# Another order of the stages of a software-pipelined decoder layer, on all four compute engines

## The chip, the cores and the metric

The kernel runs on one core of a Trainium2 chip. The metric is the device time of one execution in microseconds (us); runs before the change are given as a median of three. The profile is of one execution of its own. The core has four compute engines with a queue of instructions each: TensorE (PE; its weight loads are listed as PEld), VectorE (DVE), ScalarE (ACT) and GpSimd (POOL). SyncE (SP) only issues transfers here. Each queue runs in order, and engines meet by semaphores.

## The reference, cut to what matters

The input x has 4 batches of 256 tokens with 128 features. An entry part (a linear attention that sums over the four batches at each position, then a cross attention, each with a residual and a layer norm) gives the x of the layers below. Then six layers follow, each a windowed attention and a gated feed-forward, and a last residual and layer norm.

```
for i in range(6):
    x = attn_layer(shift_tokens(x), Wqkv[i], q_scale[i], k_scale[i], Wo[i]) + x
    x = ffn_layer(shift_tokens(x), ln_g[i], ln_b[i], W1[i], b1[i], W2[i], b2[i]) + x

attn_layer: q, k, v = split(x @ Wqkv)               # 16 heads of 64
            q, k = rotary(l2norm(q) * qs), rotary(l2norm(k) * ksc)
            sim = 8 * q k^T in windows of 32, looking back one window, masked
            out = softmax(sim) @ v, heads joined, @ Wo
ffn_layer:  xn = layernorm(x) * g + bln
            a, gate = split(xn @ W1 + b1)           # 341 each
            return a * gelu(gate) @ W2 + b2
```

## The kernel before, in words

Layers and batches make 24 passes of 256 tokens, numbered s = 4 * layer + batch. Passes of one layer don't depend on each other; pass s needs the x that pass s - 4 left. Everything is f32, and x lies in SBUF throughout.

One pass is cut into stages, each a function that takes the pass and a part number:

- `project` 0 to 11 (line 692): x times 512 columns of Wqkv for 128 tokens. Parts 0 to 7 give q and k, 8 to 11 give v.
- `square` (894, ScalarE) squares a projected part, `sums` (1016, VectorE) adds the squares per head, `rotate` (1040, 1044, VectorE) multiplies with the rotary tables into `rope` and `rope_b`, and `combine` (1183, GpSimd) adds these two. For the first pass of a layer `rotate` 0 also makes the tables (1027).
- `norms` (1052 to 1066, VectorE) makes the reciprocal square roots of all the sums of a pass in 13 small operations, after `sums` 7. `normalise` 0 to 7 (1191, GpSimd) multiplies them in.
- `turn` 0 to 7 (699) transposes q and k, `keep_turned` (911, ScalarE) copies the result to SBUF; `keep_v` (903, ScalarE) copies v.
- `scores` 0 to 3 (710, 717): a mask product and 64 small products. `lower` (1074, 1078, VectorE) subtracts the row maximum, `expose` (918, ScalarE) takes the exp, `turn_probs` (733) transposes, `keep_probs` (924, ScalarE) copies.
- `weigh` 0 to 3 (750): probabilities times v. `evacuate` (1084, 1089, VectorE) divides by the sum. `turn_o` 0 to 3 (761) transposes, `keep_o` (931, ScalarE) copies, `out` 0 and 1 (774) multiply with Wo, `add_attention` (1095, 1096, VectorE) adds to x.
- Layer norm: `center` (781), `square_x` (939, 940, ScalarE), `variance` (787), `keep_var` (1100, VectorE), `root` (1196, GpSimd), `spread` (795), `norm_x` (1107, VectorE), `scale_x` (949, ScalarE).
- Feed-forward: `gates`, `values`, `third` (802: two gate chunks, two value chunks, the third chunk of both), `gelu` (957) and `gelu_third` (963, and 964, an exp on one element that loads exp's table again) on ScalarE, `hidden` (1123) and `hidden_third` (1114) on VectorE, `contract` (830), `add_feed` (1133, 1134, VectorE).

The order is written out by hand. Each engine has a function `step(i)`, run for i from 0 to 26, that lists its stages with a lag: `go(stage, i, lag, part)` runs the stage for pass i - lag, if there is one. So a step holds stages of three or four passes: projections of one pass beside scores of the pass before it and the feed-forward of the one before that. Only the order of these calls and their lags set what is queued behind what; the waits inside the stages are by pass and part, and stay valid in another order.

Eight PSUM banks are shared out: two `front` banks for projections and turns, one each for `scores` and `turned`, two for `weighed`, two `back` banks for everything from `turn_o` to `contract`. The lists `FRONT` and `BACK` (219 to 224) name the users of the front and back banks in TensorE's order; the users take the two banks in turn, and `front_bank` and `back_bank` make each user wait until the reader of the bank's last user is done. So the order also decides which read a matmul has to wait for.

SyncE issues the weights of the next layer as their last reader finishes, and three copies per pass of v to `v_late`, moved by 32 rows.

Of the kernel before, what the change touches and what calls it, by code (L numbers as in the profile page):

```python
# [51 lines left out]
def build(nc, a, out):  # L52
    ctx = ExitStack()
    with ctx:
# [134 lines left out]
        def live(s):  # L189

            return type(s) is tuple or 0 <= s < PASSES
# [11 lines left out]
        def go(stage, i, lag, *which):  # L203

            s = plus(i, -lag)
            if live(s):
                stage(s, *which)
# [7 lines left out]
        def window(side, u):  # L215

            return 4 * (u // 2) + 2 * side + u % 2

        FRONT = [("project", 0, 1), ("turn", 7, 2), ("project", 1, 1), ("project", 2, 1), ("project", 3, 1),
               ("project", 4, 1), ("project", 5, 1), ("project", 6, 1), ("project", 7, 1), ("project", 8, 1),  # L220
               ("project", 9, 1), ("project", 10, 1), ("project", 11, 1), ("turn", 0, 1), ("turn", 1, 1),
               ("turn", 2, 1), ("turn", 3, 1), ("turn", 4, 1), ("turn", 5, 1), ("turn", 6, 1)]
        BACK = [("turn_o", 1, 3), ("turn_o", 2, 3), ("out", 0, 3), ("turn_o", 3, 3), ("center", 0, 3),
               ("gates", 0, 3), ("values", 0, 3), ("third", 0, 3), ("contract", 0, 3), ("turn_o", 0, 2)]
        LAST_LAG = 3

        def front_of(name, n):
            return [u[:2] for u in FRONT].index((name, n)) % 2

        def back_of(name, n):  # L230
            return [u[:2] for u in BACK].index((name, n)) % 2

# [413 lines left out]
        def _(pe):  # L646
            mm = nc.tensor.matmul

            def front_bank(name, n, s):

                bank, user, j, p = before(FRONT, 2, name, n, s)
                if user == "project" and j < 8:
# [178 lines left out]
                last.then_inc(s_ffo, 1)  # L831

            def step(i):
                go(project, i, 1, 0)
                go(turn, i, 2, 7)
                go(weigh, i, 3, 3)
                go(scores, i, 2, 0)
                go(project, i, 1, 1)
                go(turn_o, i, 3, 1)
                go(project, i, 1, 2)  # L840
                go(scores, i, 2, 1)
                go(turn_o, i, 3, 2)
                go(out, i, 3, 0)
                go(project, i, 1, 3)
                go(turn_o, i, 3, 3)
                go(project, i, 1, 4)
                go(scores, i, 2, 2)
                go(out, i, 3, 1)
                go(project, i, 1, 5)
                go(project, i, 1, 6)  # L850
                go(turn_probs, i, 2, 0)
                go(center, i, 3)
                go(scores, i, 2, 3)
                go(variance, i, 3)
                go(project, i, 1, 7)
                go(weigh, i, 2, 0)
                go(spread, i, 3)
                go(project, i, 1, 8)
                go(turn_probs, i, 2, 1)
                go(gates, i, 3)  # L860
                go(project, i, 1, 9)
                go(project, i, 1, 10)
                go(values, i, 3)
                go(turn_probs, i, 2, 2)
                go(third, i, 3)
                go(project, i, 1, 11)
                go(turn, i, 1, 0)
                go(weigh, i, 2, 1)
                go(turn, i, 1, 1)
                go(turn, i, 1, 2)  # L870
                go(turn_probs, i, 2, 3)
                go(weigh, i, 2, 2)
                go(turn, i, 1, 3)
                go(turn, i, 1, 4)
                go(contract, i, 3)
                go(turn, i, 1, 5)
                go(turn_o, i, 2, 0)
                go(turn, i, 1, 6)

            entry_tensor(pe)  # L880
            pe.wait_ge(s_const, C_LOADS)
# [5 lines left out]
        def _(act):  # L887
# [76 lines left out]
                fn(warm[:, :], warm[:, :], ACT.Exp, scale=0.0)  # L964

            def step(i):
                go(square, i, 1, 2)
                go(keep_o, i, 3, 2)
                go(square, i, 1, 3)
                go(expose, i, 2, 0)  # L970
                go(keep_o, i, 3, 3)
                go(square, i, 1, 4)
                go(expose, i, 2, 1)
                go(square, i, 1, 5)
                go(square, i, 1, 6)
                go(square_x, i, 3)
                go(keep_probs, i, 2, 0)
                go(square, i, 1, 7)
                go(scale_x, i, 3)
                go(expose, i, 2, 2)  # L980
                go(keep_probs, i, 2, 1)
                go(keep_v, i, 1, 8)
                go(expose, i, 2, 3)
                go(gelu, i, 3)
                go(keep_v, i, 1, 9)
                go(keep_v, i, 1, 10)
                go(keep_probs, i, 2, 2)
                go(keep_v, i, 1, 11)
                go(keep_turned, i, 1, 0)
                go(keep_turned, i, 1, 1)  # L990
                go(keep_turned, i, 1, 2)
                go(gelu_third, i, 3)
                go(keep_turned, i, 1, 3)
                go(keep_turned, i, 1, 4)
                go(keep_probs, i, 2, 3)
                go(keep_turned, i, 1, 5)
                go(keep_turned, i, 1, 6)
                go(square, i, 0, 0)
                go(keep_turned, i, 1, 7)
                go(square, i, 0, 1)  # L1000
                go(keep_o, i, 2, 0)
                go(keep_o, i, 2, 1)

            entry_scalar(act)
            act.wait_ge(s_zero, ZEROED)
# [4 lines left out]
        def _(dve):  # L1010
# [124 lines left out]
                    op0=ALU.add, op1=ALU.add).then_inc(s_x2, 1)  # L1135

            def step(i):
                go(rotate, i, 1, 6)
                go(sums, i, 1, 7)
                go(norm_x, i, 3)  # L1140
                go(rotate, i, 1, 7)
                go(lower, i, 2, 3)
                go(norms, i, 1)
                go(evacuate, i, 2, 0)
                go(evacuate, i, 2, 1)
                go(hidden, i, 3)
                go(hidden_third, i, 3)
                go(evacuate, i, 2, 2)
                go(rotate, i, 0, 0)
                go(sums, i, 0, 0)  # L1150
                go(add_feed, i, 3)
                go(lower, i, 1, 0)
                go(evacuate, i, 2, 3)
                go(rotate, i, 0, 1)
                go(sums, i, 0, 1)
                go(rotate, i, 0, 2)
                go(sums, i, 0, 2)
                go(lower, i, 1, 1)
                go(sums, i, 0, 3)
                go(rotate, i, 0, 3)  # L1160
                go(sums, i, 0, 4)
                go(rotate, i, 0, 4)
                go(add_attention, i, 2)
                go(lower, i, 1, 2)
                go(rotate, i, 0, 5)
                go(sums, i, 0, 5)
                go(sums, i, 0, 6)
                go(keep_var, i, 2)

            entry_vector(dve)  # L1170
            dve.wait_ge(s_const, C_LOADS)
# [3 lines left out]
        @block.gpsimd  # L1175
        def _(pool):
            tt = nc.gpsimd.tensor_tensor

            def combine(s, n):
                c, t = divmod(n, 2)  # L1180
                ch = rope[:, t, c * CH:(c + 1) * CH]
                pool.wait_ge(s_rmul, at(8, s, n))
                tt(ch, ch, rope_b[:, n % 4, :], ALU.add).then_inc(s_radd, 1)  # L1183

            def normalise(s, n):
                c, t = divmod(n, 2)
                if n == 0:
                    pool.wait_ge(s_rn, at(NORM_STEPS, s, NORM_STEPS - 1))
                pool.wait_ge(s_radd, at(8, s, n))
                ch3 = rope[:, t, c * CH:(c + 1) * CH].rearrange("p (h e) -> p h e", e=DH)  # L1190
                tt(ch3, ch3, rnorm[:, t, c * HC:(c + 1) * HC].unsqueeze(2).broadcast_to([P, HC, DH]),  # L1191
                   ALU.mult).then_inc(s_rope, 1)

            def root(s):
                pool.wait_ge(s_var, at(1, s, 0))
                tt(rstd[:, :], var[:, :], minus_half[:, 0:NT], ALU.pow).then_inc(s_rstd, 1)  # L1196

            def step(i):
                go(combine, i, 2, 7)
                go(normalise, i, 2, 0)  # L1200
                go(normalise, i, 2, 1)
                go(normalise, i, 2, 2)
                go(normalise, i, 2, 3)
                go(normalise, i, 2, 4)
                go(normalise, i, 2, 5)
                go(normalise, i, 2, 6)
                go(normalise, i, 2, 7)
                go(combine, i, 1, 0)
                go(combine, i, 1, 1)
                go(combine, i, 1, 2)  # L1210
                go(combine, i, 1, 3)
                go(root, i, 3)
                go(combine, i, 1, 4)
                go(combine, i, 1, 5)
                go(combine, i, 1, 6)

            entry_gpsimd(pool)
            run(step, lambda g: final_gpsimd(pool, g))
# [72 lines left out]
```

## Time and profile before

| what | value |
|---|---|
| median of 3 runs | 1047.37 us (1042.13 to 1049.05) |
| the profiled execution, its own time | 1043.53 us |
| its span, first to last instruction | 1041.6 us |
| PE busy | 935.0 us (90%) |
| DVE busy | 765.7 us (74%) |
| ACT busy | 554.2 us (53%) |
| POOL busy | 461.1 us (44%) |
| mean granted TensorE clock | 0.970 of full speed |

Busy time is the union of an engine's instructions, over the whole span. Shares of the span mix the entry (to about 72 us), the filling of the pipeline, the repeating steps, and the draining at the end, so the steps have to be read by themselves.

### The profile page before, as it was taken

The page shows a single profiled execution, that of the slowest core. Times are in us where ns is not written, and L with a number is a line of the kernel's source. Part 1 is how long each engine was busy: PE and PEld are TensorE (multiplying, and loading weights), DVE is VectorE, ACT ScalarE, POOL GpSimd, SP SyncE. Part 2 cuts the span into 40 slices and gives each one's busy share as a digit, 9 for nine tenths or more (in the row PEclk, how much of TensorE's full clock was granted, in tenths as well). Part 3 has the DMA queues.
Part 4 walks back from the last instruction along what each step waited for, and adds up shares of the span by engine and source line. Part 5 has one row for each costly group of instructions (what it writes and reads, how often), then busy time and mean ns, then how long its engine had stood idle before and what let it go on. Part 6 is the DMA issues. An engine that isn't in the chain of part 4 may idle for free.

```text
span 1041.6 us, 36229 instructions
## 1 busy us (share of the span) xinstructions
PE 935.0 (90%) x15696; PEld 650.8 (62%) x15792; DVE 765.7 (74%) x1553; ACT 554.2 (53%) x1017; POOL 461.1 (44%) x420
## 2 busy tenths in 40 slices
PE   5777799999999999999899999999999999999774
PEld 3452466666666666666667666666666766666653
DVE  4545877887797797797688788779779878768322
ACT  1124446646646655655655665664665565566430
POOL 0016445545544544553544654554554455355100
PEclk9878999999999999999999999999999999999985
DMA  6001001301202201202202211210211111111000
GB/s 195 1 0 36 14 27 54 87 4 38 79 3 64 79 2 55 64 16 60 68 2 58 60 39 47 58 39 23 59 44 52 49 39 45 37 38 31 9 1 21
DMA packets 26893, 44.19 MB, mean 42 GB/s; under 512 B 4432, under 2 KB 15248, under 8 KB 26736
## 3 DMA queue, kind: packets, MB, share of 16 engines
q1 hardware_dynamic: 26736, 41.87, 14.0%
q8 instruction: 126, 2.06, 0.8%
q14 instruction: 31, 0.25, 0.1%
HBM read 18.97 MB, written 0.52 MB: 19 GB/s over the span
## 4 chain that ended last, share of the span: by engine, by line
PE 68%; DVE 18%; issue 7%; POOL 4%; ACT 2%; DMA 1%; SPq 1%; POOLq 0%; DVEq 0%
PE front L692 16%; PE scores L717 10%; PE front L699 9%; PE back L774 8%; PE weighed L750 7%; PE back L761 4%; POOL rope L1191 3%; PE back L830 3%; DVE rope L1040 2%; DVE rope_b L1044 2%; PE turned L733 2%; DVE ssq_c L1052 2%; DVE probs L1078 2%; DVE rnorm L1066 2%; DVE rn_tmp L1062 2%
## 5 line engine op out<-in xcount | busy, mean ns | idle before, releaser
L1183 POOL TENSOR_TENSOR rope<-rope,rope_b 128x512 f32<-128x512 f32 x192 | 241.5, 1273 | 259.7 <-DVE rope_b L1044 259.7
L692 PE MATMUL front<-wqkv,xk 128*128 128x512 f32 x576 | 301.9, 621 | 9.4 <-DVE rope_b L1044 9.3
L894 ACT ACTIVATE sq<-front 128x512 f32<-128x512 f32 x192 | 115.6, 602 | 254.9 <-PE front L692 254.9
L1191 POOL TENSOR_TENSOR rope<-rope,rnorm 128x512 f32<-128x512 f32 x192 | 195.7, 1057 | 71.7 <-DVE rnorm L1066 71.7
L1040 DVE TENSOR_TENSOR rope<-front,rot 128x512 f32<-128x512 f32 x192 | 131.0, 682 | 99.2 <-ACT sq L894 82.9
L692 PEld LDWEIGHTS front<-wqkv,xk 128*128 128x128 f32 x576 | 99.7, 194 | 55.9 <-issue 22.2
L717 PE MATMUL scores<-qk_t 64*32 64x64 f32 (+1 forms) x6144 | 107.0, 215 | 29.8 <-issue 21.5
L1016 DVE TENSOR_REDUCE ssq<-sq 128x8 f32<-128x512 f32 x192 | 128.0, 677 | 4.6 <-ACT sq L894 4.5
L1044 DVE TENSOR_TENSOR rope_b<-front,rot 128x512 f32<-128x512 f32 x192 | 130.5, 680 | 0.0
L911 ACT COPY qk_t<-front 128x512 f32<-128x512 f32 x192 | 109.9, 584 | 38.5 <-PE front L699 33.3
L699 PE MATMUL front<-ident,rope 128*128 128x128 f32 x768 | 116.4, 280 | 8.2 <-POOL rope L1191 5.8
L699 PEld LDWEIGHTS front<-ident,rope 128*128 128x128 f32 x768 | 84.6, 141 | 54.7 <-POOL rope L1191 33.8
L717 PEld LDWEIGHTS scores<-qk_t 64*32 64x32 f32 x6144 | 90.5, 107 | 37.9 <-issue 37.9
L774 PE MATMUL back<-o_t,wo 128*128 128x256 f32 x384 | 93.3, 386 | 0.7 <-ACT o_t L931 0.7
L802 PE MATMUL back<-xg,w 128*128 128x256 f32 (+1 forms) x288 | 78.9, 399 | 15.2 <-ACT gate L957 13.4
L1196 POOL TENSOR_TENSOR rstd<-var,minus_half 128x2 f32<-128x2 f32 x24 | 17.0, 707 | 156.1 <-DVE var L1100 156.1
L750 PEld LDWEIGHTS weighed<-v_late,probs_t 64*32 64x32 f32 x3072 | 65.5, 105 | 30.3 <-issue 30.2
L750 PE MATMUL weighed<-v,probs_t 64*32 64x65 f32 x3072 | 82.2, 225 | 0.0
L750 PE MATMUL weighed<-v_late,probs_t 64*32 64x65 f32 x3072 | 81.2, 224 | 0.5 <-issue 0.5
L774 PEld LDWEIGHTS back<-o_t,wo 128*128 128x128 f32 x384 | 69.1, 190 | 10.4 <-ACT o_t L931 0.9
L931 ACT COPY o_t<-back 128x512 f32<-128x512 f32 x96 | 53.8, 586 | 36.7 <-PE back L761 36.7
L802 PEld LDWEIGHTS back<-xg,w 128*128 128x128 f32 (+1 forms) x288 | 48.4, 181 | 39.7 <-ACT gate L957 18.9
(173 smaller groups left out, 1288.9 us busy)
## 6 DMA issues: line engine op xcount, KB each, us to landing
v_late<-v SPq DMA_DIRECT2D x48, 390.0 KB
wqkv<-in_wqkv SPq DMA_DIRECT2D x36, 256.0 KB, 2.7
v_late<-v SPq DMA_DIRECT2D x24, 130.0 KB
wo<-in_wo SPq DMA_DIRECT2D x6, 512.0 KB, 3.9
w<-in_w SPq DMA_DIRECT2D x6, 341.0 KB, 5.6
w<-in_w SPq DMA_DIRECT2D x6, 192.0 KB, 2.8
qk_scale<-in_qk_scale SPq DMA_DIRECT2D x6, 128.0 KB, 4.4
o_t<-in_x_nb SPq DMA_DIRECT2D x1, 512.0 KB, 3.5
```

Of the source, the lines that this page charges most:

```text
L692: mm(bank[:, :], xk[:, b, t * P:(t + 1) * P], wqkv[:, c * CH:(c + 1) * CH], start=True, stop=True).then_inc(s_proj, 1)
L699: last = nc.tensor.transpose(bank[:, j * P:(j + 1) * P], rope[:, t, c * CH + j * P:c * CH + (j + 1) * P], ident[:, :])
L717: last = mm(PS[32 * u:32 * u + 32, hh * KW + KW - n:hh * KW + KW], qk_t[r:r + 64, 0, hh, w * WIN:(w + 1) * WIN], qk_t[r:r + 64, 1, hh, lo: ...
L750: last = mm(PO[32 * u:32 * u + 32, side, j * VW:(j + 1) * VW], probs_t[r:r + 64, g * GH + j, 32 * u:32 * u + 32], keys, start=True, stop=T ...
L774: last = mm(bank[:, 0:N], wo[:, c, :], o_t[:, c, :], start=(c == 0), stop=(c == 7), skip_group_check=True)
L802: return mm(bank[0:m, col:col + N], w1[:, w0:w0 + m], xg[:, :], start=True, stop=True, skip_group_check=True)
L894: fn(sq[:, n % 4, :], PF[front_of("project", n)][:, :], ACT.Square).then_inc(s_sq, 1)
L1016: nc.vector.tensor_reduce(ssq[:, t, c * HC:(c + 1) * HC], sq[:, n % 4, :].rearrange("p (h e) -> p h e", e=DH), AX.X, ALU.add).then_inc(s_s ...
L1040: tt(a3, x3, ta.broadcast_to([P, HC, DH]), ALU.mult)
L1044: tt(b4, x4, tb4.broadcast_to([P, HC, 2, DH // 2]), ALU.mult).then_inc(s_rmul, 1)
L1183: tt(ch, ch, rope_b[:, n % 4, :], ALU.add).then_inc(s_radd, 1)
L1191: tt(ch3, ch3, rnorm[:, t, c * HC:(c + 1) * HC].unsqueeze(2).broadcast_to([P, HC, DH]), ALU.mult).then_inc(s_rope, 1)
```

## The change

The four compute engines get another `step` function: the same stages, each once per step, in another order, and some with another lag (the stage then belongs to another pass at that place). `FRONT` and `BACK` follow TensorE's new order. SyncE's `step` and all stages stay as they are. Among the moves: projections 0, 1 and 2 of a pass stand at the end of the step before (lag 0 in place of 1); `turn` 7, `weigh` 3, `turn_o` 1 and 2 and `scores` 0 move to the end of a step; both parts of `out` stand ahead of `scores` 2; `third` comes ahead of `values`; on VectorE `keep_var` and `lower` 2 stand directly ahead of `norms`, and `norm_x` behind them; on GpSimd `root` stands last, followed in the next step by `combine` 5, and `combine` 6 and 7 stand between the `normalise` calls; on ScalarE `scale_x`, `keep_v` 11, `expose` 3, `keep_turned` 0 and `gelu` follow one another, and `gelu_third` is last.

```diff
@@ -216,12 +216,12 @@
 
     return 4 * (u // 2) + 2 * side + u % 2
 
-FRONT = [("project", 0, 1), ("turn", 7, 2), ("project", 1, 1), ("project", 2, 1), ("project", 3, 1),
-       ("project", 4, 1), ("project", 5, 1), ("project", 6, 1), ("project", 7, 1), ("project", 8, 1),
-       ("project", 9, 1), ("project", 10, 1), ("project", 11, 1), ("turn", 0, 1), ("turn", 1, 1),
-       ("turn", 2, 1), ("turn", 3, 1), ("turn", 4, 1), ("turn", 5, 1), ("turn", 6, 1)]
-BACK = [("turn_o", 1, 3), ("turn_o", 2, 3), ("out", 0, 3), ("turn_o", 3, 3), ("center", 0, 3),
-       ("gates", 0, 3), ("values", 0, 3), ("third", 0, 3), ("contract", 0, 3), ("turn_o", 0, 2)]
+FRONT = [("project", 3, 1), ("project", 4, 1), ("project", 5, 1), ("project", 6, 1), ("project", 7, 1),
+       ("project", 8, 1), ("project", 9, 1), ("project", 10, 1), ("project", 11, 1), ("turn", 0, 1),
+       ("turn", 1, 1), ("turn", 2, 1), ("turn", 3, 1), ("turn", 4, 1), ("project", 0, 0),
+       ("turn", 5, 1), ("turn", 6, 1), ("project", 1, 0), ("turn", 7, 1), ("project", 2, 0)]
+BACK = [("turn_o", 3, 3), ("out", 0, 3), ("center", 0, 3), ("gates", 0, 3), ("third", 0, 3),
+       ("values", 0, 3), ("contract", 0, 3), ("turn_o", 0, 2), ("turn_o", 1, 2), ("turn_o", 2, 2)]
 LAST_LAG = 3
 
 def front_of(name, n):
...
@@ -831,51 +831,51 @@
 last.then_inc(s_ffo, 1)
 
     def step(i):
-go(project, i, 1, 0)
-go(turn, i, 2, 7)
-go(weigh, i, 3, 3)
-go(scores, i, 2, 0)
-go(project, i, 1, 1)
-go(turn_o, i, 3, 1)
-go(project, i, 1, 2)
+go(project, i, 1, 3)
+go(project, i, 1, 4)
+go(turn_o, i, 3, 3)
 go(scores, i, 2, 1)
-go(turn_o, i, 3, 2)
+go(project, i, 1, 5)
 go(out, i, 3, 0)
-go(project, i, 1, 3)
-go(turn_o, i, 3, 3)
-go(project, i, 1, 4)
+go(project, i, 1, 6)
+go(out, i, 3, 1)
+go(project, i, 1, 7)
 go(scores, i, 2, 2)
-go(out, i, 3, 1)
-go(project, i, 1, 5)
-go(project, i, 1, 6)
+go(center, i, 3)
 go(turn_probs, i, 2, 0)
-go(center, i, 3)
-go(scores, i, 2, 3)
+go(project, i, 1, 8)
 go(variance, i, 3)
-go(project, i, 1, 7)
-go(weigh, i, 2, 0)
-go(spread, i, 3)
-go(project, i, 1, 8)
 go(turn_probs, i, 2, 1)
-go(gates, i, 3)
 go(project, i, 1, 9)
 go(project, i, 1, 10)
-go(values, i, 3)
+go(spread, i, 3)
+go(scores, i, 2, 3)
+go(project, i, 1, 11)
+go(weigh, i, 2, 0)
+go(turn, i, 1, 0)
+go(gates, i, 3)
+go(third, i, 3)
+go(turn, i, 1, 1)
 go(turn_probs, i, 2, 2)
-go(third, i, 3)
-go(project, i, 1, 11)
-go(turn, i, 1, 0)
+go(turn, i, 1, 2)
 go(weigh, i, 2, 1)
-go(turn, i, 1, 1)
-go(turn, i, 1, 2)
-go(turn_probs, i, 2, 3)
-go(weigh, i, 2, 2)
 go(turn, i, 1, 3)
 go(turn, i, 1, 4)
+go(values, i, 3)
+go(project, i, 0, 0)
+go(turn_probs, i, 2, 3)
+go(turn, i, 1, 5)
+go(weigh, i, 2, 2)
 go(contract, i, 3)
-go(turn, i, 1, 5)
+go(turn, i, 1, 6)
+go(project, i, 0, 1)
 go(turn_o, i, 2, 0)
-go(turn, i, 1, 6)
+go(turn, i, 1, 7)
+go(weigh, i, 2, 3)
+go(turn_o, i, 2, 1)
+go(project, i, 0, 2)
+go(scores, i, 1, 0)
+go(turn_o, i, 2, 2)
 
     entry_tensor(pe)
     pe.wait_ge(s_const, C_LOADS)
...
@@ -964,42 +964,42 @@
 fn(warm[:, :], warm[:, :], ACT.Exp, scale=0.0)
 
     def step(i):
+go(square, i, 1, 0)
+go(keep_turned, i, 2, 5)
+go(keep_probs, i, 3, 3)
+go(keep_turned, i, 2, 6)
+go(square, i, 1, 1)
+go(keep_turned, i, 2, 7)
+go(keep_o, i, 3, 0)
+go(keep_o, i, 3, 1)
 go(square, i, 1, 2)
+go(square, i, 1, 3)
+go(square, i, 1, 4)
 go(keep_o, i, 3, 2)
-go(square, i, 1, 3)
-go(expose, i, 2, 0)
 go(keep_o, i, 3, 3)
-go(square, i, 1, 4)
-go(expose, i, 2, 1)
 go(square, i, 1, 5)
 go(square, i, 1, 6)
+go(expose, i, 2, 0)
+go(square, i, 1, 7)
+go(expose, i, 2, 1)
 go(square_x, i, 3)
 go(keep_probs, i, 2, 0)
-go(square, i, 1, 7)
-go(scale_x, i, 3)
+go(keep_v, i, 1, 8)
+go(keep_v, i, 1, 9)
+go(keep_v, i, 1, 10)
 go(expose, i, 2, 2)
 go(keep_probs, i, 2, 1)
-go(keep_v, i, 1, 8)
+go(scale_x, i, 3)
+go(keep_v, i, 1, 11)
 go(expose, i, 2, 3)
+go(keep_turned, i, 1, 0)
 go(gelu, i, 3)
-go(keep_v, i, 1, 9)
-go(keep_v, i, 1, 10)
-go(keep_probs, i, 2, 2)
-go(keep_v, i, 1, 11)
-go(keep_turned, i, 1, 0)
 go(keep_turned, i, 1, 1)
 go(keep_turned, i, 1, 2)
-go(gelu_third, i, 3)
+go(keep_probs, i, 2, 2)
 go(keep_turned, i, 1, 3)
 go(keep_turned, i, 1, 4)
-go(keep_probs, i, 2, 3)
-go(keep_turned, i, 1, 5)
-go(keep_turned, i, 1, 6)
-go(square, i, 0, 0)
-go(keep_turned, i, 1, 7)
-go(square, i, 0, 1)
-go(keep_o, i, 2, 0)
-go(keep_o, i, 2, 1)
+go(gelu_third, i, 3)
 
     entry_scalar(act)
     act.wait_ge(s_zero, ZEROED)
...
@@ -1135,37 +1135,37 @@
     op0=ALU.add, op1=ALU.add).then_inc(s_x2, 1)
 
     def step(i):
+go(rotate, i, 1, 1)
+go(sums, i, 1, 1)
+go(evacuate, i, 3, 3)
+go(rotate, i, 1, 2)
+go(sums, i, 1, 2)
+go(lower, i, 2, 0)
+go(rotate, i, 1, 3)
+go(rotate, i, 1, 4)
+go(sums, i, 1, 3)
+go(lower, i, 2, 1)
+go(sums, i, 1, 4)
+go(rotate, i, 1, 5)
+go(sums, i, 1, 5)
 go(rotate, i, 1, 6)
+go(add_attention, i, 3)
+go(sums, i, 1, 6)
 go(sums, i, 1, 7)
+go(rotate, i, 1, 7)
+go(keep_var, i, 3)
+go(lower, i, 2, 2)
+go(norms, i, 1)
 go(norm_x, i, 3)
-go(rotate, i, 1, 7)
 go(lower, i, 2, 3)
-go(norms, i, 1)
 go(evacuate, i, 2, 0)
 go(evacuate, i, 2, 1)
 go(hidden, i, 3)
 go(hidden_third, i, 3)
+go(rotate, i, 0, 0)
 go(evacuate, i, 2, 2)
-go(rotate, i, 0, 0)
 go(sums, i, 0, 0)
 go(add_feed, i, 3)
-go(lower, i, 1, 0)
-go(evacuate, i, 2, 3)
-go(rotate, i, 0, 1)
-go(sums, i, 0, 1)
-go(rotate, i, 0, 2)
-go(sums, i, 0, 2)
-go(lower, i, 1, 1)
-go(sums, i, 0, 3)
-go(rotate, i, 0, 3)
-go(sums, i, 0, 4)
-go(rotate, i, 0, 4)
-go(add_attention, i, 2)
-go(lower, i, 1, 2)
-go(rotate, i, 0, 5)
-go(sums, i, 0, 5)
-go(sums, i, 0, 6)
-go(keep_var, i, 2)
 
     entry_vector(dve)
     dve.wait_ge(s_const, C_LOADS)
...
@@ -1196,23 +1196,23 @@
 tt(rstd[:, :], var[:, :], minus_half[:, 0:NT], ALU.pow).then_inc(s_rstd, 1)
 
     def step(i):
-go(combine, i, 2, 7)
+go(combine, i, 2, 5)
 go(normalise, i, 2, 0)
 go(normalise, i, 2, 1)
 go(normalise, i, 2, 2)
 go(normalise, i, 2, 3)
 go(normalise, i, 2, 4)
 go(normalise, i, 2, 5)
+go(combine, i, 2, 6)
 go(normalise, i, 2, 6)
+go(combine, i, 2, 7)
 go(normalise, i, 2, 7)
 go(combine, i, 1, 0)
 go(combine, i, 1, 1)
 go(combine, i, 1, 2)
 go(combine, i, 1, 3)
+go(combine, i, 1, 4)
 go(root, i, 3)
-go(combine, i, 1, 4)
-go(combine, i, 1, 5)
-go(combine, i, 1, 6)
 
     entry_gpsimd(pool)
     run(step, lambda g: final_gpsimd(pool, g))
```

## Rows read from the trace of the kernel before

**Rows 1.** Chain of work that ended last, contract's pieces: start us, us, what.

```profile
170.26 1.30 PE back L830 x6
...
624.53 1.30 PE back L830 x6
...
661.73 1.30 PE back L830 x6
...
963.67 1.30 PE back L830 x6
...
1015.06 1.55 PE back L830 x6
```

**Rows 2.** Busy us in one step: PE, PEld, DVE, ACT, POOL, then clock, DMA.

```profile
627.04:664.24 37.20, 35.79 (x646) 25.16 (x649) 31.39 (x63) 22.37 (x41) 19.25 (x17) 1.00 0.24 70
```

**Rows 3.** Timeline of TensorE's matmuls in that step: start us, us, instruction.

```profile
637.94 1.02 PE L692 MATMUL front<-wqkv,xk 128*128 128x512 f32 x2
...
640.16 1.99 PE L774 MATMUL back<-o_t,wo 128*128 128x256 f32 x8
...
645.95 0.61 PE L787 MATMUL back<-mean_w,xsq 128*128 128x1 f32 x4
646.42 1.10 PE L692 MATMUL front<-wqkv,xk 128*128 128x512 f32 x2
647.45 0.24 PE L750 MATMUL weighed<-v_late,probs_t 64*32 64x65 f32 x1
...
648.24 0.71 PE L795 MATMUL back<-ident,rstd 128*128 128x128 f32 x4
648.79 1.02 PE L692 MATMUL front<-wqkv,xk 128*128 128x512 f32 x2
...
650.10 1.13 PE L802 MATMUL back<-xg,w 128*128 128x256 f32 x4
651.07 1.88 PE L692 MATMUL front<-wqkv,xk 128*128 128x512 f32 x4
652.78 1.03 PE L802 MATMUL back<-xg,w 128*128 128x256 f32 x4
...
654.80 1.09 PE L802 MATMUL back<-xg,w 128*85 128x256 f32 x4 [0.55 <-ACT gate L957]
...
656.82 0.66 PE L699 MATMUL front<-ident,rope 128*128 128x128 f32 x4
```

**Rows 4.** Timeline of VectorE and GpSimd in the same step.

```profile
633.78 0.68 DVE L1040 TENSOR_TENSOR rope<-front,rot 128x512 f32<-128x512 f32 x1
...
635.57 0.68 DVE L1040 TENSOR_TENSOR rope<-front,rot 128x512 f32<-128x512 f32 x1
...
642.25 0.41 DVE L1095 TENSOR_TENSOR xk<-back,xk 64x256 f32<-64x256 f32 x1
...
647.75 4.97 POOL L1183 TENSOR_TENSOR rope<-rope,rope_b 128x512 f32<-128x512 f32 x4
...
650.53 0.68 DVE L1074 TENSOR_REDUCE negm<-scores 128x8 f32<-128x512 f32 x1
...
651.85 0.92 DVE L1052 TENSOR_SCALAR ssq_c<-ssq 128x64 f32<-128x64 f32 x1
...
655.72 8.51 POOL L1191 TENSOR_TENSOR rope<-rope,rnorm 128x512 f32<-128x512 f32 x8 [3.00 <-DVE rnorm L1066]
...
661.74 1.58 DVE L1027 TENSOR_TENSOR rot<-rot_base,qk_scale 128x512 f32<-128x512 f32 x1
```

**Rows 5.** The first of the norms by its line, all passes: ns min/median/max.

```profile
L1052 DVE TENSOR_SCALAR ssq_c<-ssq x24: 181/918/931, 90.5 to 953.8; 128x64 f32<-128x64 f32 x24
```

**Rows 6.** Timeline of ScalarE around the two gelus of the same step.

```profile
652.62 1.28 ACT L957 ACT_TABLE_LOAD   x1
...
654.64 1.07 ACT L903 COPY v<-front 128x512 f32<-128x512 f32 x2
...
660.49 1.28 ACT L964 ACT_TABLE_LOAD   x1
```

## The prediction

> **What bounds the kernel now.** I read the busy time of one repeating step first, then the chain of waits, then TensorE's timeline inside one step, and last the row of the one VectorE operation whose duration changes from pass to pass.
>
> The step is the unit. The feed-forward product of one pass (contract) comes back every 37.20 us where nothing disturbs it (624.53 to 661.73), and 21 such intervals from the first contract to the last one of a full step take 793.41 us, 37.78 each [rows 1]. So 21 x 0.58 = 12 us lie in steps that were held up, which I leave as they are. In a quiet step TensorE is busy 35.79 of 37.20 us, VectorE 31.39, ScalarE 22.37, GpSimd 19.25, at a granted clock of 1.00 [rows 2]. TensorE is the bound, and all that an order alone can win in a full step is its idle 1.41 us: 30 us over 21 steps.
>
> Where the 1.41 us are is in the timeline [rows 3]. The third expansion starts late, idle 0.55 us until ScalarE's gelu frees its bank (654.80). From there expansion (0.87) and projection (0.86) would reach turn 0 at 656.53, but it starts at 656.82, when GpSimd's first normalise is done. The rest are pieces of 0.1 to 0.3 us, among them turns at GpSimd's pace, 8.51 / 8 = 1.06 us each [rows 4].
>
> **The change, part by part.** No operation is added, removed or resized, so work and transfers are the same; only positions change. I therefore walk one step of the new order, engine by engine, with prices from rows, and look where an engine waits. Zero is the start of TensorE's variance products.
>
> Prices on TensorE, start to start [rows 3]: variance 0.47, a projection ahead of a weigh 1.03, weigh 0.79, spread 0.55, projection and probability turn 1.31 (0.86 and 0.45), two projections 1.71; a projection and a scores block take 2.22 (637.94 to 640.16), so scores cost 1.36 with the mask product.
>
> Step 1, TensorE from variance to turn 0. The new order has variance, turn_probs 1, projections 9 and 10, spread, scores 3, projection 11, weigh 0: 0.47 + 0.45 + 1.71 + 0.55 + 1.36 + 1.03 + 0.79 = 6.36 us.
>
> Step 2, what turn 0 waits for. Variance result after 0.61 [rows 3], then on VectorE keep_var (about 0.1 with the hand-over), lower 2 (650.53 to 651.85: 1.32), the norms until GpSimd starts (651.85 to 655.72: 3.87), one normalise and its hand-over (655.72 to turn 0 at 656.82: 1.10) [rows 3, 4]. Sum 7.0 us. TensorE waits 7.0 - 6.36 = 0.65 us at turn 0. Before, norm_x and the rotation of projection 7 stood ahead of the norms; now keep_var and lower 2 do.
>
> The 3.87 us hold one price that depends on the company. The first of the norms, L1052, took 0.92 us here and ended with GpSimd's four combines (652.77 and 652.72); its shortest of 24 is 0.18 us [rows 4, 5]. In the new order combine 5 stands right behind root, and root starts when keep_var is done, so GpSimd is again at work when L1052 comes (at 2.0). Combine 5 lasts 4.97 / 4 = 1.24 us; with root between 0 and as long as a combine it ends between 2.1 and 3.4, so L1052 is held between 0 and 1.3 us. I take the 0.74 us of the row, as the place is alike. The ends give a wait at turn 0 of 0 or 1.2 us, a step of 35.9 or 37.1.
>
> The Trainium skill, page SBUF — State Buffer, section Who interferes with whom, says that a tensor_scalar in a two-port mode and a GpSimd instruction exclude each other for the whole instruction, and that issue order decides. The rows of L1052 agree (0.92 beside GpSimd's work, 0.18 at least). By that rule the delay comes back in every step of the new order, since root and combine 5 are issued first; by the shortest row alone it would be gone and the step 35.9 us.
>
> Step 3, the rest of the step, each wait against TensorE's own arrival (positions are sums of the prices above; transposes 0.44, copies on ScalarE 0.5 from 1.07 for two, a rotation with its sum 1.79 on VectorE [rows 4, 6]):
> - gates at 7.5: xg is ready at 6.9, as norm_x now follows the norms (5.8). Covered, by 0.6.
> - third no longer stands behind gelu: it uses the bank of center. The 0.55 us are gone. Values has gelu's bank, but comes at 12.5, gelu ends at 10.7.
> - turn 1 at 9.3 and the later ones come 1.2 us or more behind the normalise they need, also turns 6 and 7 (17.4 and 19.1) behind combine 6 and 7 that now stand among the normalises (14.6 and 16.9). GpSimd's pace is off the path.
> - turn 3 needs the copy of turn 1, which now stands behind gelu on ScalarE (table load and two activations 652.62 to 654.64, 2.0 us [rows 6]): 11.3 against 11.5.
> - contract at 16.0: hidden_third is done at 14.9.
> - projection 2 needs rotation 1, behind square 1 and add_feed: 20.9 against 20.95.
> - scores 1 needs lower 0: 25.9 against 25.8, a wait of 0.1.
> - center needs add_attention (two halves from 0.41 us [rows 4]): 34.6 against 34.7.
>
> SyncE's orders are the same, and each load still has most of a step: projection 0 now stands late in the step before, but its weights' last reader (projection 1 of the pass before) moved with it.
>
> So a full step is 35.79 + 0.65 + 0.1 = 36.5 us against 37.2: 21 x 0.7 = 14.7 us off.
>
> Step 4, layer boundaries, 5 times. The table product L1027 took 1.58 us [rows 4] and lay in a VectorE pause; now the pause ahead of rotation 0 is 0.8 us, so 0.5 of it comes through to projection 2. +2.5 us.
>
> Step 5, fill and tail. From projection 0 to contract a pass now needs 3.07 steps (2.93 before, as projection 0 stands in the step before at 13.4 and contract at 16.0). The fill ran until 170.26 [rows 1]; I put the first contract 2 us later (ends -1 and +5). In the tail the last two intervals took 51.4 us (963.67 to 1015.06 [rows 1]); with both out products ahead of scores 2 and evacuate 3 early, I walk it as 46 (ends -8 and 0), -5 us.
>
> Step 6, close calls. Three hand-overs lie within 0.2 us; I add 2 us for the steps in which one is missed (0 to 15).
>
> Sum: -14.7 + 2.5 + 2 - 5 + 2 = -13 us. The profiled execution took 1043.53 us (span 1041.6 and 1.9 around it), so 1030 in its own terms; that run lies 3.8 below the median of 1047.37, so I give 1034.
>
> **The rivals.**
> TensorE hardly waits: 0.12. The norms find GpSimd idle or the hand-overs are shorter than taken; the step is TensorE's 35.8, another 15 us off: 1019. For it speaks the 0.18 us row; against it combine 5's place.
>
> The gain moves to another engine: 0.22. VectorE and ScalarE now meet TensorE within 0.2 us at three places, where before VectorE had one long pause ahead of rotation 0. If each place costs 0.2 to 0.3 us the step is 37.2 again; fill, boundaries and tail remain: 1034 + 14.7 = 1049, no difference that can be told (a measurement tells about 1%).
>
> ScalarE's queue becomes a loop, slower: 0.16. Norm_x behind the norms, then lower 3, its exp, the copy of turn 0, gelu, five copies, third gelu with its table load (1.28 [rows 6]), then square 0 of the next pass, rotation 0, evacuate, add_feed, rotation 1, projection 2, rotations to add_attention, center, variance. By the same prices (evacuate and add_feed taken like an attention addition, 0.85 to 1.0) this ring is 36.4 us, only 0.1 below TensorE's 36.5. From there each delay in it is the step's. It has some 25 hand-overs; 0.06 us more on each than I allow makes 38.0, 21 x 1.5 = 31 us: 1065. For it speaks that gelu now stands ahead of four copies that TensorE's turns wait for; against it that ScalarE is busy only 22.37 of 37.20 [rows 2].
>
> The forecast itself: 0.50, own range 1026 to 1042.
>
> **How the numbers follow.** Predicted 1034. Faster by over 1% means below 1037: the first rival and three quarters of the forecast, 0.12 + 0.38 = 0.50. Within 1%: the rest of it and the second rival, 0.12 + 0.22 = 0.34. Slower: 0.16. The range reaches to 1018 (TensorE bound and the good tail) and to 1053 (no gain, late fill and the missed close calls), and leaves out the slow ring and a little below.
>
> **What would show it.** Contract every 36.5 us in quiet steps; an idle of 0.6 to 0.7 us ahead of turn 0 for GpSimd's normalise, as the largest of a step; none ahead of third for gelu; L1052 still near 0.9; first contract near 172; the last two intervals near 46. The forecast is wrong if TensorE waits for rotations or for ScalarE's copies by more than 0.3 us per step (second rival) or if turns 3 to 7 wait for gelu and VectorE idles ahead of rotation 0 for the third gelu (slow ring).

## The result and the profile after

The changed kernel takes 1006.68 us (median of 4, 1005.27 to 1009.17) beside 1045.73 us for the kernel before in the same comparison: ratio 0.963, 95% interval 0.959 to 0.967. That is 3.7% faster. The sign was forecast, the size was not: 1034 was said, with a range down to 1018.

The profiled execution has a span of 1005.2 us against 1041.6, so 36.4 us are to be found. The chain of waits shows where they lie (start us, us, what; contract's pieces, as in [rows 1]):

```profile
169.45 1.49 PE back L830 x6
...
569.49 1.49 PE back L830 x6
605.72 1.49 PE back L830 x6
...
931.89 1.49 PE back L830 x6
...
978.35 1.55 PE back L830 x6
```

| part | before | after | difference | predicted |
|---|---|---|---|---|
| to the first contract | 170.3 | 169.5 | -0.8 | +2 |
| 21 quiet steps | 21 x 37.20 | 21 x 36.23 | -20.4 | -14.7 |
| what the 21 steps took beyond that | 12.2 | 1.6 | -10.6 | +2.5 and +2 |
| the last two intervals | 51.4 | 46.5 | -4.9 | -5 |
| after the last contract | 26.5 | 26.9 | +0.3 | 0 |

The third row of the table is 793.4 - 21 x 37.20 before and 762.4 - 21 x 36.23 after (931.89 - 169.45 = 762.4).

A quiet step, in busy us (length, PE, PEld, DVE, ACT, POOL, clock, as in [rows 2]):

```profile
567.05:603.28 36.23, 35.66 (x649) 25.43 (x648) 29.87 (x62) 22.34 (x42) 18.86 (x18) 1.00 0.18 47
```

TensorE's instructions are the same. Its busy time reads 35.66 us beside 35.79 before and its idle time 0.57 beside 1.41, but these two rows don't hold the same records: the trace of the kernel before has the weight loads of the 96 mask products of scores (line 710) and none of their matmuls, the trace after has all 96. In the step of [rows 2] 0.79 us of the 1.41 stand ahead of the four scores blocks, where the mask products run, so most of that was work. The idle time fell little; what fell is the time that the same work takes (0.39 us is what one mask product takes where it is recorded). The timeline of TensorE shows that the idle time left is one wait, at turn 0, and that gates and third behind it run as one block, without the 0.55 us for gelu of [rows 3]:

```profile
590.00 0.50 PE L787 MATMUL back<-mean_w,xsq 128*128 128x1 f32 x4
...
594.33 1.13 PE L692 MATMUL front<-wqkv,xk 128*128 128x512 f32 x2
...
596.82 0.66 PE L699 MATMUL front<-ident,rope 128*128 128x128 f32 x4 [0.57 <-POOL rope L1191]
597.31 1.89 PE L802 MATMUL back<-xg,w 128*128 128x256 f32 x8
```

From variance to turn 0 it is 6.82 us. VectorE and GpSimd between them, from their timeline:

```profile
590.54 0.16 DVE L1100 TENSOR_SCALAR var<-back 128x2 f32<-128x2 f32 x1
591.46 1.27 POOL L1183 TENSOR_TENSOR rope<-rope,rope_b 128x512 f32<-128x512 f32 x1
591.94 0.84 DVE L1052 TENSOR_SCALAR ssq_c<-ssq 128x64 f32<-128x64 f32 x1
595.72 6.05 POOL L1191 TENSOR_TENSOR rope<-rope,rnorm 128x512 f32<-128x512 f32 x6 [3.00 <-DVE rnorm L1066]
```

L1052 still takes 0.84 us and ends (592.78) with combine 5 (592.73), as in [rows 4].

The 12.2 us that are gone are in no quiet step. In the kernel before, the timeline of TensorE has stops inside scores 0 for which the profile names no releaser ("issue"). Seven are longer than 0.9 us, 8.1 us together; three of them:

```profile
477.48 0.43 PE L717 MATMUL scores<-qk_t 64*32 64x32 f32 x16 [0.99 <-issue]
...
516.93 0.75 PE L717 MATMUL scores<-qk_t 64*32 64x64 f32 x37 [1.18 <-issue]
...
705.96 0.53 PE L717 MATMUL scores<-qk_t 64*32 64x64 f32 x22 [1.09 <-issue]
```

The list of waits, weight loads of scores (us in total, times, longest), first before, then after:

```profile
PEld scores L717 <- issue: 37.9, 103, 1.5
```

```profile
PEld scores L717 <- issue: 43.4, 96, 0.6
```

The many short ones are there in both kernels, the long ones in the first alone.

The other 4.1 us of the 12.2 are of three kinds. One stop of 1.40 us stands ahead of a turn, in the ninth step; the weight loads list it without a releaser too (1.34 us). The step behind it ran at a granted clock of 0.96 and cost some 1.7 us more than its own stop. About 1.0 us lies at layer boundaries. TensorE's matmuls at that stop, and the step behind it:

```profile
509.05 1.03 PE L699 MATMUL front<-ident,rope 128*128 128x128 f32 x8 [1.40 <-POOL rope L1191]
```

```profile
510.08:550.14 40.06, 37.57 (x646) 26.17 (x649) 30.33 (x63) 21.93 (x40) 17.82 (x16) 0.96 0.09 25
```

After the change the 1.6 us are five layer boundaries at 0.47 us, less 0.86 us in the last interval.

### The profile page after: what moved, and what is told of

It reads as the page before. It is cut to its first block, busy times and chain, and to the rows that moved or that the text cites. A ratio compares the mean times of both kernels' runs of the same rounds, so it can differ in the third digit from the quotient of the medians.

```text
span 1005.2 us, 36326 instructions
## 1 busy us (share of the span) xinstructions
PE 929.3 (92%) x15792; PEld 654.1 (65%) x15792; DVE 761.9 (76%) x1553; ACT 553.5 (55%) x1017; POOL 461.9 (46%) x420
## 4 chain that ended last, share of the span: by engine, by line
DVE 39%; PE 38%; POOL 9%; issue 7%; ACT 5%; SPq 1%; DMA 1%; DVEq 0%; POOLq 0%; ACTq 0%
DVE rope L1040 8%; PE front L699 7%; DVE ssq L1016 7%; DVE rope_b L1044 7%; PE front L692 7%; POOL rope L1183 6%; PE back L802 5%; PE weighed L750 5%; DVE negm L1074 3%; PE back L830 3%; POOL rope L1191 3%; PE back L761 3%; DVE probs L1078 2%; DVE rn_tmp L1062 2%; DVE rn_tmp L1064 2%
## 5 line engine op out<-in xcount | busy, mean ns | idle before, releaser
L692 PE MATMUL front<-wqkv,xk 128*128 128x512 f32 x576 | 295.8, 610 | 12.1 <-DVE rope_b L1044 11.9
L911 ACT COPY qk_t<-front 128x512 f32<-128x512 f32 x192 | 107.8, 588 | 45.4 <-PE front L699 45.4
L692 PEld LDWEIGHTS front<-wqkv,xk 128*128 128x128 f32 x576 | 96.4, 192 | 54.1 <-issue 30.2
L699 PEld LDWEIGHTS front<-ident,rope 128*128 128x128 f32 x768 | 87.1, 141 | 36.7 <-POOL rope L1191 28.3
L774 PEld LDWEIGHTS back<-o_t,wo 128*128 128x128 f32 x384 | 72.8, 190 | 29.2 <-issue 21.1
L774 PE MATMUL back<-o_t,wo 128*128 128x256 f32 x384 | 90.6, 379 | 0.3 <-ACT o_t L931 0.3
L903 ACT COPY v<-front 128x512 f32<-128x512 f32 x96 | 55.8, 582 | 39.6 <-PE front L692 39.6
L1084 DVE RECIPROCAL rsum<-weighed 128x8 f32<-128x8 f32 x96 | 19.3, 201 | 76.7 <-PE weighed L750 76.7
L802 PE MATMUL back<-xg,w 128*128 128x256 f32 (+1 forms) x288 | 71.8, 387 | 1.7 <-ACT xg L949 1.1
```

Source lines behind the costliest of these rows:

```text
L692: mm(bank[:, :], xk[:, b, t * P:(t + 1) * P], wqkv[:, c * CH:(c + 1) * CH], start=True, stop=True).then_inc(s_proj, 1)
L699: last = nc.tensor.transpose(bank[:, j * P:(j + 1) * P], rope[:, t, c * CH + j * P:c * CH + (j + 1) * P], ident[:, :])
L774: last = mm(bank[:, 0:N], wo[:, c, :], o_t[:, c, :], start=(c == 0), stop=(c == 7), skip_group_check=True)
L802: return mm(bank[0:m, col:col + N], w1[:, w0:w0 + m], xg[:, :], start=True, stop=True, skip_group_check=True)
```

## The experiments

What was open: why the long stops are gone, and whether the step's gain comes from the places the prediction named. In the kernel before, weigh 3 and scores 0 stand back to back on TensorE; each is a block of 64 or more tiny products with a weight load for each. In the new order they are apart.

**e1: the two blocks apart, in the kernel before.**

```diff
 go(weigh, i, 3, 3)
-go(scores, i, 2, 0)
 go(project, i, 1, 1)
+go(scores, i, 2, 0)
```

> Kernel before, with project 1 moved between weigh 3 and scores 0 on TensorE. Question: why the 12 us of held-up steps are gone after the change. Theory (dense blocks): weigh 3 and scores 0 back to back hand TensorE about 260 instructions in 2.1 us, more than its instruction supply keeps up with, and it stops for 0.9 to 1.4 us in 7 of the scores 0 blocks. Apart, these stops are gone: no idle over 0.5 us with releaser issue inside scores; quiet step longer by 0.3 to 0.7 us, since project 1 now comes before rotation 0 has freed its bank; total -8 to +4 us. Rival (transfers): the stops come from loads under way at that time, and stay, 5 to 8 of them. Rival (place in the code): some stops stay, in other blocks.

Measured 1058.48 us, ratio 1.0134 (1.0104 to 1.0164). The list of waits:

```profile
PEld scores L717 <- issue: 31.4, 96, 0.6
```

The long stops in scores are gone. The stop ahead of a turn in the ninth step stays, at 1.99 us in the timeline. The quiet step became longer by more than expected, 38.17 us, because project 1 and scores 1 now wait for VectorE (idle 0.79 and 0.40 us):

```profile
444.90 1.13 PE L692 MATMUL front<-wqkv,xk 128*128 128x512 f32 x2 [0.79 <-DVE rope_b L1044]
449.13 1.10 PE L717 MATMUL scores<-qk_t 64*32 64x64 f32 x64 [0.40 <-DVE probs L1078]
```

So the total is no measure of the stops here (21 x 0.97 = 20 us more for the step, about 7 less for what is beyond); the rows are.

**e2: the two blocks back to back, in the changed kernel.**

```diff
 go(weigh, i, 2, 3)
+go(scores, i, 1, 0)
 go(turn_o, i, 2, 1)
 go(project, i, 0, 2)
-go(scores, i, 1, 0)
 go(turn_o, i, 2, 2)
```

> Changed kernel, with scores 0 put directly behind weigh 3 (turn_o 1 and project 2 follow). Theory (dense blocks): stops of 0.9 to 1.4 us inside scores 0 come back, in 5 to 9 steps, and cost 6 to 14 us over the changed kernel's 1006.7. Rival (transfers): nothing comes back, within 3 us. Rival (place in the code): no stops, or not in scores 0.

Measured 1038.95 us, ratio 0.9951 (0.9928 to 0.9975): 32 us above the changed kernel, more than twice what was expected. TensorE's timeline has the stops again, seven inside scores 0. They are 0.46 to 1.39 us long, and only the two over 1 us, shown here, have the length that was expected. There are also two new waits in every step:

```profile
289.04 1.15 PE L717 MATMUL scores<-qk_t 64*32 64x64 f32 x35 [1.39 <-issue]
...
596.28 1.12 PE L692 MATMUL front<-wqkv,xk 128*128 128x512 f32 x2 [0.71 <-DVE rope_b L1044]
...
598.51 1.10 PE L717 MATMUL scores<-qk_t 64*32 64x64 f32 x64 [0.67 <-DVE probs L1078]
...
971.96 0.87 PE L717 MATMUL scores<-qk_t 64*32 64x64 f32 x46 [1.10 <-issue]
```

The quiet step is 37.56 us: project 2 comes 1.36 us later behind scores 0, so rotation 2 and lower 0 are late, and a projection and scores 1 wait 0.71 + 0.67 us. That is 28 us; what the steps took beyond came back from 1.6 to 8.7 us, 4.5 of it in six of the stops and 1.9 in a lower granted clock behind the longest (0.54 from 289 to 292 us). The stops return where the blocks meet, as the theory said; the price of the later project 2 I had missed.

**e3: the kernel before with its program shifted.** 40 small matmuls stand ahead of the first step.

```diff
+for k in range(40):
+    mm(PS[:, k:k + 1], ident[:, :], mean_w[:, 0:1], start=True, stop=True, skip_group_check=True)
 run(step, lambda g: final_tensor(pe, g))
```

> Kernel before, with 40 small matmuls ahead of the first step on TensorE, which shift the place of every later instruction in its program and nothing else (they leave the result alone and cost 2 to 4 us at the start). Theory (dense blocks, with the stop where the supply's next piece falls due): as many stops, 5 to 9, but in other steps or at another of the 64 products than before (before: steps with contracts 245, 283, 471, 510, 699, 886 and 925, 5 to 37 products left). Rival (transfers): the same steps as before.

Measured 1059.24 us, one execution. The matmuls cost 17 us, not 2 to 4: each is recorded as two matmuls with a weight load each, and TensorE ran them at a granted clock of 0.50, that is at 1.2 GHz (80 matmuls in 16.86 us). The first contract is at 187.80. The stops are in other steps:

```profile
344.54 0.31 PE L717 MATMUL scores<-qk_t 64*32 64x32 f32 x7 [1.21 <-issue]
...
382.50 0.64 PE L717 MATMUL scores<-qk_t 64*32 64x64 f32 x28 [1.05 <-issue]
...
797.32 0.49 PE L717 MATMUL scores<-qk_t 64*32 64x64 f32 x18 [1.29 <-issue]
```

Counted in intervals from the first contract, the stops of before were in the third, fourth, ninth, tenth, fifteenth, twentieth and twenty-first; now they are in the fifth, sixth, eleventh, twelfth and seventeenth, the same pattern two steps later. Data, transfers and waits of the steps are those of before; the place of the instructions in TensorE's program differs, and everything comes 17 us later. That speaks against the transfers of data as the cause and for the supply of instructions: the stop comes where a point that recurs in the program falls into the dense pair of blocks.

The traces show that supply. The list of DMA queues of the kernel before has one of kind instruction with 126 packets (packets, MB, share of 16 engines):

```profile
q8 instruction: 126, 2.06, 0.8%
```

Each has 16 KB, and the trace holds its start and length. All seven stops in scores 0 begin between 0.06 us ahead of the end of such a packet and 0.56 us behind it, and end 1.34 to 1.48 us behind it; in e2 the seven end 1.2 to 1.6 us behind a packet, here the five 1.2 to 1.6. The stop ahead of a turn does so too (1.44 us in the kernel before, 1.33 in e1). No other transfer ran during the stops in scores 0. For the stop that ended at 705.96, first the 1.04 us of the packet, then the stop (share and GB/s of DMA last):

```profile
703.49:704.53 1.04, 0.78 (x65) 0.71 (x60) 1.04 (x3) 0.24 (x1) 0.00 (x0) 1.00 0.06 16
704.87:705.96 1.09, 0.01 (x1) 0.01 (x1) 1.08 (x3) 0.00 (x0) 1.04 (x1) 1.00 0.00 0
```

The stop ahead of a turn is different in this: transfers of data moved 282 GB/s during it (DMA share 0.97), so they may have had a part in it; they are not enough alone, as this kernel has the same transfers in its ninth step and no stop there.

The count of instructions gives the pattern. The trace after has 32,269 records of TensorE and 126 packets, 256 to a packet, and 1324 in a step; I estimate from this that the end of a packet moves by 1324 - 5 x 256 = 44 instructions from step to step and is back at its place after 256 / 44 = 5.8 steps, about the distance of the stops. The 160 instructions added here are worth 160 / 44 = 3.6 steps, which is 2.2 steps short of a full turn: the pattern two steps later.

**e4: combine 5 away from the norms, in the changed kernel.**

```diff
-go(combine, i, 2, 5)
 go(normalise, i, 2, 0)
 ...
 go(normalise, i, 2, 4)
+go(combine, i, 2, 5)
 go(normalise, i, 2, 5)
```

> Changed kernel, with combine 5 on GpSimd moved from the place behind root to the place directly ahead of normalise 5. Theory (turn 0 waits for the norms, and L1052 for combine 5): L1052 falls from 0.84 to about 0.2 us, the idle ahead of turn 0 from 0.57 us to 0 to 0.1, the step from 36.23 to 35.6 us, total 10 to 13 us less than the changed kernel. Rival (another ring is as long): L1052 falls, but the step stays above 36.0 us and the total within 4 us.

Measured 992.67 us, ratio 0.9505 (0.9478 to 0.9532), 14 us below the changed kernel (13 by the two ratios), a little more than expected: the best version here, and faster than both. L1052 by its line, the chain's contracts, and a step's busy time:

```profile
L1052 DVE TENSOR_SCALAR ssq_c<-ssq x24: 183/184/192, 88.6 to 904.6; 128x64 f32<-128x64 f32 x24
```

```profile
561.74 1.49 PE back L830 x6
597.33 1.49 PE back L830 x6
```

```profile
561.74:597.33 35.59, 34.89 (x646) 25.44 (x649) 29.22 (x63) 22.35 (x42) 18.84 (x18) 1.00 0.15 39
```

L1052 takes 0.18 us in every pass, the wait at turn 0 is gone, and the step is 35.59 us, 0.64 less. What is left of idle time in it, 0.70 us, stands ahead of the four scores blocks, where this trace too lacks the matmuls of the mask products; TensorE waits for no other engine. So in the changed kernel the place of combine 5 was worth 0.64 us per step.

**e5: third ahead of values, in the kernel before.**

```diff
-("values", 0, 3), ("third", 0, 3)            # in BACK
+("third", 0, 3), ("values", 0, 3)
...
-go(values, i, 3)
+go(third, i, 3)
 go(turn_probs, i, 2, 2)
-go(third, i, 3)
 go(project, i, 1, 11)
 ...
 go(turn, i, 1, 2)
+go(values, i, 3)
```

> Kernel before, with third put where values stood and values behind turns 1 and 2 (and these two swapped in the list of the back banks). Theory (the step is a ring from rotation 0 over VectorE's rotations, the norms and turn 0; TensorE's wait for gelu only fills time in which turn 0 must wait anyway): the idle of 0.55 us for gelu goes, turn 0 starts no earlier after rotation 0, and values' 0.87 us now come behind turn 0; quiet step 37.6 to 38.2, total 8 to 20 us more. Rival (the wait for gelu is a loss of its own): quiet step 36.6 to 36.8, total 8 to 12 us less.

Measured 1062.33 us, ratio 1.0168 (1.0115 to 1.0221); quiet step 38.06 us. The wait for gelu is gone, and 1.45 us are waited for at project 11 (for ScalarE's copy of v, which stands behind gelu there) and turn 0, about gelu's 0.55 and values' 0.87 together:

```profile
629.14 1.13 PE L692 MATMUL front<-wqkv,xk 128*128 128x512 f32 x2 [1.03 <-ACT v L903]
...
630.69 0.65 PE L699 MATMUL front<-ident,rope 128*128 128x128 f32 x4 [0.42 <-POOL rope L1191]
```

From rotation 0 on VectorE to turn 0 it is 28.02 us in both kernels (628.80 to 656.82 before, 602.67 to 630.69 here). So the 0.55 us for gelu were no loss in the kernel before: turn 0 had to wait for the norms anyway, and values' 0.87 us, which had filled that time, now came behind it.

**e6: combine 5, 6 and 7 together ahead of normalise 0, in the changed kernel.**

```diff
 go(combine, i, 2, 5)
+go(combine, i, 2, 6)
+go(combine, i, 2, 7)
 go(normalise, i, 2, 0)
 ...
-go(combine, i, 2, 6)
 go(normalise, i, 2, 6)
-go(combine, i, 2, 7)
 go(normalise, i, 2, 7)
```

> Changed kernel, with combine 5, 6 and 7 together behind root and ahead of normalise 0, where the change has only combine 5. Theory (every one of the first norms, not only L1052, waits for the GpSimd instruction under way): L1052 0.8, L1053 and L1057 1.2 us each in place of 0.2, the idle ahead of turn 0 up by 2 us, step 37.8 to 38.8, total 30 to 55 us more than the changed kernel. Rival (only the first is held, GpSimd then finds the norms ahead of it): step within 0.2 us of 36.23, total within 5 us of the changed kernel.

Measured 1073.04 us, ratio 1.0271 (1.0228 to 1.0313), 66 us above the changed kernel, where 30 to 55 were expected. GpSimd and VectorE in the timeline:

```profile
625.39 3.73 POOL L1183 TENSOR_TENSOR rope<-rope,rope_b 128x512 f32<-128x512 f32 x3
625.87 0.84 DVE L1052 TENSOR_SCALAR ssq_c<-ssq 128x64 f32<-128x64 f32 x1
626.63 1.31 DVE L1053 TENSOR_SCALAR minus_half_ssq<-ssq 128x64 f32<-128x64 f32 x1
627.86 1.31 DVE L1057 TENSOR_SCALAR rnorm<-ssq_c 128x64 int32<-128x64 int32 x1
629.21 0.20 DVE L1059 TENSOR_SCALAR rnorm<-rnorm 128x64 int32<-128x64 int32 x1
```

Each of the first three operations ends with one combine; the fourth finds GpSimd idle. Half of the steps are 38.40 us, as expected; the other half take 40.1 us, for which no theory had a price. There the granted clock fell after the long wait at turn 0 (idle 2.73 us; busy time by stretch, clock third from the end):

```profile
632.92 0.66 PE L699 MATMUL front<-ident,rope 128*128 128x128 f32 x4 [2.73 <-POOL rope L1191]
```

```profile
603.42:643.50 40.08, 37.34 (x649) 26.56 (x649) 32.04 (x63) 22.65 (x42) 18.77 (x17) 0.96 0.13 34
...
633.00:637.00 4.00, 4.00 (x15) 3.03 (x16) 1.21 (x3) 3.40 (x6) 4.00 (x5) 0.61 0.66 184
```

**e7: GpSimd's part of the change alone, in the kernel before.**

```diff
-go(combine, i, 2, 7)
 go(normalise, i, 2, 0)
 ...
+go(combine, i, 2, 6)
 go(normalise, i, 2, 6)
+go(combine, i, 2, 7)
 go(normalise, i, 2, 7)
 ...
-go(combine, i, 1, 6)
```

> Kernel before, with one part of the change alone: on GpSimd combine 6 and 7 go directly ahead of normalise 6 and 7. Theory (L1052 waits for a combine; turn 7 stays where it was): L1052 falls from 0.92 to about 0.2, normalise 0 starts 0.7 us sooner in the step, but normalise 7 ends 1.8 us later and turn 7, still early in the next step, waits for it: step 37.5 to 38.2, total 5 to 20 us more. Rival (this part is worth its 0.7 us by itself): step 36.5 to 36.9, total 6 to 15 us less.

Measured 1060.43 us, ratio 1.0143 (1.0085 to 1.0202). The quiet step is 37.63 us, as expected. L1052 fell to 0.18 us, but turn 7, early in TensorE's next step, now waits for normalise 7:

```profile
631.78 0.65 PE L699 MATMUL front<-ident,rope 128*128 128x128 f32 x4 [0.83 <-POOL rope L1191]
```

The part is a loss in the old order. In the new one, where turn 7 stands at the end of its own step, the only wait is at turn 0, so it costs nothing there.

This kernel has TensorE's program of the kernel before, and its five stops in scores 0 leave 11, 16, 22, 5 and 27 products, five of the seven numbers of before (11, 33, 16, 37, 22, 5, 27): the stops come back at the same instructions.

## Why the prediction missed, point by point

- **Bound and list of waits.** That TensorE bounds the step holds for the new order: the one wait left in it, at turn 0, was forecast (0.65 us, measured 0.57), and without it the step is TensorE's alone (e4). It doesn't hold for the step of before, which a ring over VectorE's rotations, the norms and turn 0 set (e5).
- **The 1.41 us and the 35.79 us: right by luck.** The prediction took all of the 1.41 us as idle time that an order can win, and the other pieces in it as turns at GpSimd's pace. But 0.79 us of it were the mask products without a record. On the other side it took 35.79 us as work that stays, while the new order does the work with the mask products in 35.66 and the old order needs more (36.25 in e7, which has TensorE's old order and records them). The two errors nearly cancel: 35.79 + 0.65 + 0.1 stood for 35.66 + 0.57 + 0. The 0.27 us between 36.5 and 36.23 are 5.7 us over 21 steps. Which hand-overs inside TensorE's work became shorter is open.
- **L1052 beside combine 5.** That the delay comes back in the new order held. I took 0.74 us for it from the row; it is 0.84 - 0.18 = 0.66, and e4 shows it is worth 0.64 us per step.
- **Third behind gelu.** That this wait goes was right, but I listed the 0.55 us as part of what stands in the way. e5 shows that alone it is worth nothing: the wait only filled time in which turn 0 had to wait for the norms.
- **Held-up steps: the step that failed.** "So 21 x 0.58 = 12 us lie in steps that were held up, which I leave as they are." They were not left: 12.2 us became 1.6. The prediction put this term at no change without giving a reason; I had taken stops with no releaser for accidents that any order meets. e1 and e2 show for the stops in scores 0, 8.1 of the 12.2 us, that they come with the order: apart they go, back to back they come. The stop ahead of a turn and the lower clock behind it, some 3 us, are gone after the change but not in e1; what in the new order removed them is open. With the 2.5 and 2 us that I had put on top, this row of the table has 15 of the 23 us by which the profiled executions gained more than forecast.
- **Layer boundaries and close calls.** A step at a boundary takes 0.5 us more, as walked (72.93 for two steps where 72.46 is quiet), but about 1.0 us lay there before too. The close calls cost nothing that can be seen.
- **Fill and tail.** Tail -4.9 for -5. The fill did not become longer (-0.8 for +2); I counted the longer way of a pass to contract; that the shorter steps in it made up for this is likely, and not tested.
- **The rivals.** TensorE hardly waiting (35.8) was not this kernel but is e4, at 35.59. Neither the shifted gain nor the slow ring came: ScalarE's queue delayed no turn that the profile shows.

The stops in scores 0 are shown to depend on which blocks meet (e1, e2) and on the place in the program (e3, e7), and each of them ends at nearly the same distance behind a packet of instructions. So it is the supply of instructions that runs short. What takes the 1.2 to 1.6 us from the end of a packet to the next product, no row shows.

## What to carry to other kernels

Sort the time of a repeating kernel into quiet steps and the rest before pricing a new order, and look at what the rest is: stops without a releaser inside dense blocks of tiny products belong to the order, and here a projection between two such blocks removed them. Compare such stops with the packets of the instruction queues, and count the records of each line before comparing busy times of two traces. A wait seen on the bounding engine is worth removing only if nothing else ends as late. On VectorE keep short tensor_scalar operations that the next stage waits for away from GpSimd's long ones: moving one 1.27 us addition by five places was worth 1.3 to 1.4% of the kernel.

## What the runs showed of the hardware that was not expected

- A queue of three combines holds three VectorE operations in a row, 0.84, 1.31 and 1.31 us where 0.18 to 0.20 is normal (e6); VectorE gets in once per GpSimd instruction. The Trainium skill, page SBUF — State Buffer, section Who interferes with whom, says that a tensor_scalar in a two-port mode and a GpSimd instruction exclude each other for a whole instruction. The rows of e6 agree, for each operation by itself, though no row names the mode.
- TensorE's granted clock stayed at 1.00 with a wait of 0.57 us per step, and fell (0.61 over 4 us, that is partly at 1.2 GHz) behind a wait of 2.73 us in every other step of e6, at 1.7 us a time. It fell behind some of the shorter stops too (0.77 from 515 to 520 us in the kernel before, around the stop of 1.18 us; 0.54 behind the stop of 1.39 us in e2), and not behind the 1.40 us that end at 894.02: the length of one stop does not tell it.
- 64 products and their loads take 1.10 us where the supply holds. Stops of 0.5 to 1.4 us, each ending 1.2 to 1.6 us behind the end of a packet of 256 instructions, come in five to seven of the 24 passes where two such blocks meet.
